# Mixture of experts around linear attention: one sort of all tokens in place of two groups, and every tile's weights copied by DMA

## What was changed

The program is replaced by one of a different layout, for the same computation:

- All 2048 tokens are sorted at once: 23 tiles for each feed-forward layer instead of 30.
- First layer: normalized rows are written to DRAM in token order; the inverse permutation is computed on the chip (one-hot products), and GpSimd gathers each tile's rows by one indirect DMA. Results still go back through DRAM (16 gathers).
- Last layer: the rows, with token number and gate weight appended (130 floats), are scattered in three groups (8, 4, 4 blocks) into a region per expert that was filled with pad rows; five tiles are fixed after the first two groups, the other 18 after the last. The output in DRAM is first set to x, and each tile's result is added to it by one indirect DMA with add; bounds checking drops pad rows.
- Weights: W1 is held as fp16 high and low with the bias and the mean folded in on TensorE, W2 as fp32; a tile's copy is still 4 KB a partition, and DMA makes all 23 copies of each layer.
- The second product is four fp32 products instead of twelve fp16 ones; VectorE no longer splits the gelu's result.
- Attention: convolution by five fp32 products on TensorE with weights multiplied by the taps; division folded into q.
- The loops over turns are unrolled.

```diff
-GROUPS = 2
-GTILES = (TOKENS // GROUPS - EXPERTS) // P + EXPERTS
-NT = GROUPS * GTILES
+NT = (TOKENS - EXPERTS) // P + EXPERTS
+EARLY = -(-(3 * TOKENS // 4 - EXPERTS * (P - 1)) // P)
+LATE = NT - EARLY
+RING, RW, RX, RY = 3, 6, 8, 6
...
+        def copied(n):
+
+            return False
...
+            def load_weights(n):
+                if copied(n):
+                    return
+                e = sp.value_load(expert[0:1, n:n + 1], min_val=0, max_val=EXPERTS - 1)
+                if n >= RW:
+                    sp.wait_ge(y_ready, n - RW + 1)
+                sp.dma_start(ring[:, n % RW, :], table[:, bass.ds(e, 1), :]).then_inc(w_landed[n % RW], 16)
...
+            for n in range(NT):
+                wait_slot_x(pool, n)
+                nc.gpsimd.indirect_dma_start(
+                    out=ringX[:, n % RX, 0:D], out_offset=None, in_=rows0,
+                    in_offset=bass.IndirectOffsetOnAxis(ap=idx[:, n:n + 1], axis=0)).then_inc(x_gathered[n % RX], 16)
...
+            for i in range(NT):
+                n = NT + i
+                pool.wait_ge(y_copied, n + 1)
+                nc.gpsimd.indirect_dma_start(
+                    out=out, out_offset=bass.IndirectOffsetOnAxis(ap=ringX[:, n % RX, D:D + 1].bitcast(U32), axis=0),
+                    in_=ybuf[:, i % RY, :], in_offset=None, bounds_check=TOKENS - 1, oob_is_err=False,
+                    compute_op=ALU.add).then_inc(added[i % RY], 16)
...
+            def hidden(n):
+
+                wait_weights(pe, n)
+                pe.wait_ge(xl_ready, n + 1)
+                if n >= RING:
+                    pe.wait_ge(gelu_ready, n - RING + 1)
+                hb, w, r = bank[n % RING], ring16[:, n % RW, :], n % RING
+                for c in range(HC):
+                    o = hb[:, c * P:(c + 1) * P]
+                    hi, lo = w[:, c * P:(c + 1) * P], w[:, HIDDEN + c * P:HIDDEN + (c + 1) * P]
+                    nc.tensor.matmul(o, hi, xh[:, r, :], start=True, stop=False)
+                    nc.tensor.matmul(o, hi, xl[:, r, :], start=False, stop=False)
+                    last = nc.tensor.matmul(o, lo, xh[:, r, :], start=False, stop=True)
+                last.then_inc(hid_ready, 1)
+
+            def project(n):
+
+                pe.wait_ge(gelu_ready, n + 1)
+                if n >= 2:
+                    pe.wait_ge(y_copied, n - 1)
+                o = bank[3 + n % 2][:, 0:D]
+                nc.tensor.matmul(o, isrow[0:BPARTS, n:n + 1].to_broadcast([BPARTS, P]), bias[0:BPARTS, 0:D], start=True, stop=False)
+                for c in range(HC):
+                    last = nc.tensor.matmul(o, act[:, n % RING, c * P:(c + 1) * P], ring[:, n % RW, HIDDEN + c * P:HIDDEN + (c + 1) * P],
+                                            start=False, stop=(c == HC - 1))
+                last.then_inc(y_ready, 1)
...
+            place1(1)
+            weigh(2, *GROUPS1[1], pay[:, 8:12, D + 1])
+            early_tiles()
+            scales(U_F1 + 2, 2)
+            choose(3, *GROUPS1[2], 2, ld1, hot1[2])
+            place1(2)
+            weigh(3, *GROUPS1[2], pay[:, 12:16, D + 1])
+            late_tiles()
+            experts(1)
```

More of the change, by code:

```diff
@@ L70, in constants, with program @@
     f[:, C_SINR:C_SINR + SEQ] = sin.reshape(2, P, P).transpose(1, 0, 2).reshape(P, SEQ)
[L71 to L86, removed]
+    h = np.zeros((P, H_END), np.float16)
+    h[:, H_BEFORE:H_BEFORE + P] = np.triu(np.ones((P, P)), 1)
+    h[:, H_ONES:H_ONES + P] = 1
+    h[:, H_IOTA:H_IOTA + P] = np.arange(P)
+    h[:, H_NEGID:H_NEGID + P] = -np.eye(P)
+    sel = np.zeros((P, EXPERTS, P))
+    for e in range(EXPERTS):
+        sel[:, e, 0] = (part < 3) & (expert == e)
+    h[:, H_SEL:H_END] = sel.reshape(P, EXPERTS * P)
     return f, h
-def program(nc, x_in, wr_in, br_in, w1_in, b1_in, w2_in, b2_in, wattn_in, lepe_in, cf_in, ch_in, out):
+def program(nc, x_in, wr_in, br_in, w1_in, b1_in, w2_in, b2_in, wattn_in, lepe_in, taps_in, cf_in, ch_in, out):
     with ExitStack() as ctx:
@@ L118, in program @@
[L118 to L133, removed]
@@ L144, in program @@
-        act = sb("act", [P, RING, HIDDEN])
[L145 to L152, removed]
+        lepe_b, taps, convw = sb("lepe_b", [P, 1]), sb("taps", [P, TAPS, P]), sb("convw", [P, TAPS, P])
@@ L179, in program @@
[L179 to L184, removed]
+        rspread = sb("rspread", [P, 4 * HEADS, DK])
+        qn, att = sb("qn", [P, STEP]), sb("att", [P, 2, SEQ])
+        x_loaded = [sem(f"x_loaded{c}") for c in range(4)]
@@ new lines, in _ @@
+            for a in range(4):
+                sp.wait_ge(x_updated, a + 1)
+                sp.dma_start(out[a * STEP:(a + 1) * STEP, :].rearrange("(t p) d -> p t d", p=P), x[:, 4 * a:4 * a + 4, :]
+                             ).then_inc(out_set, 16)
+            for i in range(NT):
+                if i == 0:
+                    sp.wait_ge(tables_ready, 2)
+                    sp.wait_ge(scattered[0], 16 * 8)
+                    sp.wait_ge(scattered[1], 16 * 4)
+                if i == EARLY:
+                    sp.wait_ge(tables_ready, 3)
+                    sp.wait_ge(scattered[2], 16 * 4)
+                load_rows(NT + i)
+                load_weights(NT + i)
@@ new lines, in sort_back @@
+            def sort_back(t, tiles):
+                nc.gpsimd.indirect_dma_start(
+                    out=yback[:, t, :], out_offset=None, in_=sorted_y[0:tiles * P, :],
+                    in_offset=bass.IndirectOffsetOnAxis(ap=pos0[:, t:t + 1].bitcast(U32), axis=0)).then_inc(back_done[t], 16)
+            pool.wait_ge(y_stored[0], 16 * 3)
+            pool.wait_ge(y_stored[1], 16 * 2)
+            for t in range(NB // 2):
+                sort_back(t, LEVEL)
+            pool.wait_ge(y_stored[0], 16 * 4)
@@ new lines, in _ @@
+            pool.wait_ge(y_stored[1], 16 * 4)
+            for t in range(NB // 2, NB):
+                sort_back(t, NT)
+            pool.wait_ge(cleared, 16 * 5)
+            for g, (t0, nb) in enumerate(GROUPS1):
+                pool.wait_ge(pay_ready, g + 1)
+                pool.wait_ge(coef_ready, g + 2)
+                pool.wait_ge(pos1_ready, g + 1)
+                for t in range(t0, t0 + nb):
+                    nc.gpsimd.indirect_dma_start(
+                        out=rows1, out_offset=bass.IndirectOffsetOnAxis(ap=pos1[:, t:t + 1], axis=0),
+                        in_=pay[:, t, :], in_offset=None).then_inc(scattered[g], 16)
@@ new lines, in normalize, with raw_copy @@
+            def normalize(u, family, blocks, into):
+                sc.wait_ge(scale_ready, u + 1)
+                for t in blocks:
+                    last = nc.scalar.activation(into(t), x[:, t, D - into(t).shape[-1]:D], ACT.Identity,
+                                                scale=rstd[family][:, t:t + 1], bias=shift[family][:, t:t + 1])
+                return last
+            def raw_copy(k, chunk, b):
+                sc.wait_ge(raw_turned, k + 1)
+                nc.scalar.copy(xrT[:, chunk, :], bank[b][:]).then_inc(xrT_ready, 1)
@@ new lines, in experts @@
+            def experts(f, between=lambda i: None):
+                n0 = f * NT
+                for i in range(3):
+                    turned_high(n0 + i)
+                for i in range(2):
+                    gelu(n0 + i)
+                for i in range(NT):
+                    if i + 3 < NT:
+                        turned_high(n0 + i + 3)
+                    if i:
+                        y_out(n0 + i - 1)
+                    if i + 2 < NT:
+                        gelu(n0 + i + 2)
+                    between(i)
+                y_out(n0 + NT - 1)
@@ new lines, in norm_attention, with normalize_attention @@
+            def norm_attention(a):
+                sc.wait_ge(att_turned, a + 1)
+                for b in range(2):
+                    last = nc.scalar.activation(xaT[a][:, b, TAPS // 2:TAPS // 2 + SEQ], bank[5][:, b * SEQ:(b + 1) * SEQ], ACT.Copy,
+                                                accum_out=xsum[a][:, b:b + 1])
+                last.then_inc(xaT_ready, 1)
+            def normalize_attention(a):
+                if a == 0:
+                    sc.wait_ge(rows0_written, 64)
+                normalize(U_ATT + a, 1, (4 * a + 2, 4 * a + 3), lambda t: xn[:, t, :]).then_inc(att_xn[1], 1)
@@ new lines, in _, with first_norms @@
+            for e in range(EXPERTS):
+                w1_lo(e)
+                if e + 2 < EXPERTS:
+                    w1_hi(e + 2)
+            probability(0, 0, NB, ld0)
+            def first_norms(i):
+                if i == NT - 2:
+                    deviations(U_ATT)
+                    normalize_attention(0)
+            experts(0, first_norms)
+            norm_attention(0)
+            values(0)
+            deviations(U_ATT + 1)
+            normalize_attention(1)
+            gates(0)
@@ L545, in _ @@
+                if a == 1:
+                    deviations(U_F1)
+                if a == 2:
+                    probability(1, 0, 8, ld1)
```

(138 more changed lines are left out.)

1279 lines of the change are left out of this document (622 added, 657 removed).

## What the kernel has to compute

```python
def ffn(x):                       # x: normalized rows
    probs = softmax(x @ Wr + br)
    e = argmax(probs)             # one expert of 8 per token
    h = gelu(x @ W1[e] + b1[e])   # 128 -> 512
    return (h @ W2[e] + b2[e]) * max(probs)

def attn(x):                      # x: normalized rows
    q, k, v, g = x@Wq.T, x@Wk.T, x@Wv.T, x@Wg.T
    q, k = rope(q), rope(k)       # 8 heads of 16
    num = scale * q @ (k.T @ v) + sum(v)
    den = scale * q @ sum(k) + seq_len
    return ((num / den + conv5(v, lepe_w) + lepe_b) * g) @ Wo.T

x = x + 0.5 * ffn(layernorm(x))
x = x + attn(layernorm(x))
x = x + 0.5 * ffn(layernorm(x))
```

## Baseline

| | before |
|---|---|
| time, median of 3 runs | 269.44 us (269.38 to 269.54) |
| profiled execution: its time / its span | 269.75 us / 267.9 us |
| TensorE matmul busy | 181.5 us (68%) |
| VectorE busy | 192.6 us (72%) |
| ScalarE busy | 126.3 us (47%) |
| GpSimd busy | 81.4 us (30%) |
| DMA, mean over the span | 42.80 MB, 160 GB/s |

### Its profile

The page is one execution under the profiler, slowest core; times in us unless marked ns, Lnnn a source line. Parts: engine busy times, 40 slices in busy tenths (PEclk is TensorE's granted clock), DMA queues, the critical chain, the costliest instruction groups (busy, mean ns, idle before and its releaser), DMA issues. The chain is left out here.

```text
span 267.9 us, 6208 instructions
## 1 busy us (share of the span) xinstructions
PE 181.5 (68%) x2080; PEld 156.6 (58%) x2080; DVE 192.6 (72%) x506; ACT 126.3 (47%) x286; POOL 81.4 (30%) x79
## 2 busy tenths in 40 slices
PE   0251711999999948980796689643896989999100
PEld 0251510899999946750684488522796979999100
DVE  0978983578777795786869697875799676877431
ACT  2893601765666675652423241212844556666300
POOL 3014887500017200371021030660005600650271
PEclk9999999999999999998598866985899899999755
DMA  6999255588889901110000000416166659893152
GB/s 183 344 329 337 89 198 192 179 284 283 274 294 305 307 9 32 47 41 20 0 4 1 0 0 2 186 49 225 32 207 219 229 187 306 294 313 127 55 152 59
DMA packets 38330, 42.80 MB, mean 160 GB/s; under 512 B 3116, under 2 KB 30884, under 8 KB 38308
## 3 DMA queue, kind: packets, MB, share of 16 engines
q1 hardware_dynamic: 28112, 34.34, 37.4%
q0 software_dynamic: 2048, 4.20, 5.8%
q10 hardware_dynamic: 8148, 3.99, 5.3%
HBM read 12.51 MB, written 9.04 MB: 80 GB/s over the span
## 5 line engine op out<-in xcount | busy, mean ns | idle before, releaser
L343 POOL DMA_INDIRECT yback<-sorted_y,pos x32 | 32.5, 1017 | 86.3 <-DMA sorted_y<-ybuf 77.7
L333 POOL DMA_INDIRECT sorted_x<-xs,pos x32 | 36.6, 1143 | 44.3 <-issue 44.3
L408 ACT ACTIVATE act<-bank 128x512 f32<-128x512 f32 x60 | 35.8, 598 | 23.5 <-PE bank L935 14.6
L933 PE MATMUL bank<-ringT,ring 128*128 128x128 f16 x240 | 45.9, 227 | 0.0
L934 PE MATMUL bank<-ringT,ring 128*128 128x128 f16 x240 | 45.9, 227 | 0.0
L935 PE MATMUL bank<-ringT,ring 128*128 128x128 f16 x240 | 45.8, 227 | 0.0
L951 PE MATMUL bank<-ring,actl 128*128 128x128 f16 x240 | 43.9, 221 | 0.0
L949 PE MATMUL bank<-ring,acth 128*128 128x128 f16 x240 | 43.9, 221 | 0.0
L950 PE MATMUL bank<-ring,acth 128*128 128x128 f16 x240 | 43.8, 221 | 0.0
L666 DVE TENSOR_TENSOR actl<-act,acth 128x512 f16<-128x512 f32 x60 | 41.8, 696 | 2.1
L401 ACT COPY ringT<-bank 128x256 f16<-128x256 f16 x60 | 22.3, 371 | 41.1 <-PE bank L911 40.9
(11 more groups left out here) (118 smaller groups left out, 378.9 us busy)
## 6 DMA issues: line engine op xcount, KB each, us to landing
ring<-rows SPq DMA_DIRECT2D x40, 512.0 KB, 3.4
ringX<-sorted_x SPq DMA_DIRECT2D x20, 192.0 KB
sorted_y<-ybuf ACTq DMA_DIRECT2D x20, 192.0 KB, 2.8
w1f<-w_in SPq DMA_DIRECT2D x2, 1024.0 KB, 9.0
w2f<-w_in SPq DMA_DIRECT2D x4, 512.0 KB, 7.1
sorted_x<-zeros SPq DMA_DIRECT2D x2, 960.0 KB, 10.2
x<-x_in SPq DMA_DIRECT2D x2, 512.0 KB, 4.4
out<-x SPq DMA_DIRECT2D x8, 128.0 KB, 2.0
```

Source lines behind the costliest of these rows:

```text
L333: nc.gpsimd.indirect_dma_start(out=sorted_x, out_offset=bass.IndirectOffsetOnAxis(ap=pos[g][:, t:t + 1], axis=0), in_=xs[g][:, t, :], in_o ...
L343: nc.gpsimd.indirect_dma_start(out=yback[g][:, t, :], out_offset=None, in_=sorted_y[0:(g + 1) * GTILES * P, :], in_offset=bass.IndirectOff ...
L408: nc.scalar.activation(act[:, s % RING, :], bank[s % RING][:], ACT.Gelu, scale=1.0 / WSCALE).then_inc(gelu_ready, 1)
L933: nc.tensor.matmul(o, hi, xh, start=False, stop=False, skip_group_check=True)
```

## Timing with the edit

New time over old: 1.0632, so slower.

| | before | after |
|---|---|---|
| time, median | 269.41 us (267.62 to 269.54, 4 runs) | 287.12 us (284.02 to 289.57, 4 runs) |
| profiled execution: its time / its span | 269.75 / 267.9 us | 284.02 / 282.2 us |

The changed kernel is slower: ratio 1.0632, 95% interval 1.0576 to 1.0688.

A forecast was written before the change was run, and what follows sets the result against it. DMA was taken to limit the tiles of both layers at 2.1 us each. Tiles, prelude, middle and tail summed to 269.4 - 19 - 6 - 2 - 13 = 229.4 us; predicted 229 us, range 214 to 247.

The forecast's parts named there:

- five stages: The forecast's split of the span: prelude to first tiles, first layer's tiles, middle between layers, last layer's tiles, tail.
- the last layer's tiles cost 23 x 2.1 = 48 us, since DMA bandwidth is the limit: Last layer: weights and rows by DMA at 2.1 us a tile exceed TensorE's 1.5 to 1.8; 9 us less than before.
- the first layer's tiles cost 48 us: First layer: the same 23 tiles at 2.1 us each, limited by DMA, 9 us less than before.
- the middle gets 2 us shorter: Between the layers, 84.5 us before: convolution's 13.7 us leave VectorE, but last group's routing, placing and tables intervene; -2 us.
- first tiles 6 us sooner: Prelude: no sorting scatter, but a longer routing chain with inverse permutation, then a gather; -6 us.
- the tail 13 us shorter: After the last projection: 18.5 us of store, gathers, adds and stores become one indirect add, 1.1 + 0.3 + 3 to 5 us.
- The way in which it could end slower: Both layers: DMA copies plus indirect adds take 3 us a tile, 46 tiles 138 us, not 96; about 273 us; slower 0.06.

## Review

### Why the prediction was wrong

The forecast was 229 us, made of five stages; the kernel took 287.12 us, 6.3% more than before. The profiled execution's span went from 267.9 to 282.2 us.

**The main cause of the measured outcome.** Two losses together made the kernel slower. The larger lies between the two layers: 115.5 us where the kernel before took 84.8, which is 30.7 us lost against 16.4 us gained in all other stages. What it consists of is read from the traces and only in part tested (below). The other is tested: with every weight copy left to DMA, SyncE issues two transfers for each tile of the last layer, weights and rows, each at an address that it reads first. That takes it 2.66 us a tile, more than the 2.0 us that TensorE needs. The 23 tiles took 57.0 us, what 30 tiles took before, so the larger sort earned nothing there. With the weights of odd tiles copied by VectorE again, the kernel took 267.06 us, a ratio of 0.9883 to the kernel before instead of 1.0632; in the traces that is 7.6 us less in the last layer's tiles, 3.0 in the first layer's, and the rest in other stages. With one of SyncE's reads left out in 18 tiles, and all but the same bytes moving, it took 278.43 us. Neither undid the loss between the layers: with VectorE's copies it is still 27 us.

**Step: the last layer's tiles cost 23 x 2.1 = 48 us, since DMA bandwidth is the limit.** This failed. They took 57.0 us. The forecast counted bytes and left out who issues them. Bandwidth wasn't the first limit: with SyncE's queue moving the same bytes and less for SyncE to do the tiles took 52.5 us, and with four more row slots and no other change, the whole chain of waits from 212 to 255 us was SyncE's reading and issuing. Behind SyncE stands a second limit, slots of rows that stay held until an indirect add has landed (3.4 to 5.2 us from its start, of which GpSimd is busy 1.56 us). With twelve slots and half the copies on VectorE the tiles took 44.3 us and TensorE was the limit.

**Step: the first layer's tiles cost 48 us.** They took 47.9 us, but for another reason, so the match is luck. TensorE and not DMA set the pace, 1.9 to 2.0 us a tile: with half the copies on VectorE and the DMA share down from 0.88 to 0.71, the pace stayed. The forecast took fp32 products of 128 columns at 0.15 us, the busy time per instruction, while the trace has two instructions for each: the second product of a tile is four products in eight instructions, 55.5 us busy for 46 tiles, 1.2 us a tile and not 0.6 us. In this layer GpSimd gathers the rows, so SyncE issues one transfer a tile and isn't the limit.

**Step: the middle gets 2 us shorter.** This was the largest miss: it got 30.7 us longer. The forecast subtracted the convolution's 13.7 us from VectorE and didn't price what was put in the way. Three parts were read from the traces:

- Up to the first chunk's addition, 37.6 us for 27.9. 8.8 MB of pad rows fill the queues from about 90 to 119 us, and the gathers back take 6.6 us to land (median). With the pads written earlier they landed in 2.6 us and this part took 32.1 us, but the first layer then started 7.9 us later: the pads cost the kernel in both places. 4.2 us of this part stay unexplained.
- The four chunks, 54.3 us for 45.6. The convolution moved to TensorE as 20 products of 512 fp32 columns, 0.86 us each at full clock. It was tempting to call these the cause, but with 16 of them left out the chunks took 61.7 us, as the mean granted clock fell from 0.95 to 0.76. Of the 8.7 us, 2.7 lie between the first and the second addition, at a granted clock of 1.00, and 6.1 between the third and the fourth, at 0.73. What they are made of stays open.
- From the fourth chunk's addition to the last layer's first second product, 23.6 us for 11.3. The forecast named this routing as standing in the way and gave it no price. In the kernel before, the rows of the first tiles left for their places ahead of the fourth chunk's addition. Now the first tiles need the second of three groups, and VectorE places that group only behind the last chunk; then come four scatters on GpSimd, and row loads 2.3 to 2.8 us apart on SyncE, with TensorE at half clock throughout. This was read from the trace and tested in one way only: with five weight copies issued before the row loads, the first product came no sooner in the traced execution, as they then held SyncE until 206 us, 3 us past the landing of the rows. An earlier placing of the second group was not tried.

**Step: first tiles 6 us sooner.** This failed: they came 0.2 us sooner (50.9 us for 51.1). The forecast set the missing scatter against a longer routing and a gather; no run separates what these cost.

**Step: the tail 13 us shorter.** Right in direction; it gained 7.9 us (10.9 us for 18.8). The forecast priced one add. But the last adds leave GpSimd 1.86 us apart, the last one from 274.0 to 275.6 us, and the span ends 6.6 us after that.

**The way in which it could end slower** was put as 3 us a tile in both layers with a middle no shorter, 273 us, and all ways of ending slower together at a chance of 6%. A part of it happened: 2.5 us a tile in one layer, and a middle much longer. The chance given was far too low: it rested on stages priced by removed work and bytes, while the new orders of issue were not priced at all.

### What to carry to other kernels

When copies move from a compute engine to DMA, count the issuing engine's time per tile, with every address it reads, beside bytes over bandwidth; here 2.66 us of issuing outweighed 2.0 us of products, at a DMA share of 0.83. When a limit is taken away, look for the one right behind it (here the row slots held until an indirect add has landed), and test both together. For a rewritten program, price the new chain between stages (pads, placing, scatter, first loads), and not only the work that left an engine.

### What the runs showed of the hardware

- SyncE took 0.61 + 0.15 us to read the expert's number and ready the address and 0.27 + 0.16 us for the row's, 0.50 us to issue a weight copy of 512 KB, and 0.35 us to issue a row load of 65 KB.
- An indirect DMA with add took GpSimd 1.56 us and had landed 4.4 us after its start (median; 3.6 us with half the weight copies on VectorE), against 0.96 us and 2.6 us (with the pads out of the way) for an indirect gather of 128 rows.
- Less work on TensorE made a stage longer in the one run with it: with 16 long products out, the mean granted clock in 48 us fell from 0.95 to 0.76 and the four chunks took 61.7 us for 54.3.
- An fp32 product showed as two instructions of TensorE: 128 columns took 0.30 us for the pair by busy time, 512 columns 0.86 us at full clock.
